# Gated cross-attention blocks: attended-value products and output products in pairs of steps, with four places for VectorE's results

## Chip, cores and metric

One core of one Trainium2 chip runs the whole program. The metric is device time in microseconds (us) of one execution. TensorE (PE in the profile) does the matrix products and loads its stationary operands in separate instructions (PEld); VectorE is DVE, ScalarE is ACT, GpSimd is POOL, and SP issues the DMAs.

## What is computed

Four layers follow one another on 16 sequences of 56 tokens (896 columns, kept as features by tokens). The change is in the last two, which are the same code with different weights (`l` = 0 and 1 here):

```
qn   = layernorm(x, ln_q_g, ln_q_b);  q = qn @ Wq * scale;  k, v = split(media @ Wkv)
out  = softmax(mask(q k^T)) v                      # 16 heads of 64, 1500 media rows
x    = x + tanh(attn_gate) * (out @ Wo)            # INNER = 16*64 = 1024, DIM = 256
h    = layernorm(x, ln_ff_g, ln_ff_b)
x    = x + tanh(ff_gate) * (gelu(h @ W1) @ W2)
```

## The kernel before

Each engine has its own program, written in order by hand, and semaphores join them. In a gated block the kernel first makes the queries, then walks over the 16 sequences and leaves for every head the softmax-weighted media rows in `rows` (not yet multiplied by the value weights, not yet divided by the softmax sums, whose inverses are in `y_den`). Then comes the part that is changed, `projected(l, h, between)`, for h = 0 and h = 1: the two halves of the tokens, 448 columns each.

`projected` has eight steps (XT = 8), each for two heads:

- the attended product, line 2079: for each of the two heads a 128-row by 64-column weight `x_wv` times 448 columns of `rows`; the two heads lie in the two column halves of the array and run side by side. All is f32, and each f32 matmul shows as two records, so one step is four records.
- VectorE, line 1486: takes the step's PSUM bank, multiplies by `y_den`, and writes 128x448 into `XA[:, m % 2, half(h)]`: two places, used in turn.
- the output product, line 2089: two 128x128 weights of `x_wo` (mo = 0, 1) times that place, summed over the eight steps in two PSUM banks; again two records each, so four records a step.

On PE the order is a software pipeline by one step: attended product m, then the call `between[m]` if there is one, then output product m - 1. A wait for VectorE (`emptied`) stands ahead of each output product. The attended products turn through PSUM banks 0 to 3.

For h = 1 there are two calls in `between`: after attended product 1 `forward_mean(l, 0)` (line 1661 in `half_mean`: the layer norm's mean over the features of the first half, four records), and after attended product 3 `half_variance("nf", l, 0)` (line 1667, four records). Between them lie VectorE's subtraction of the mean (`centre`, line 1441, written in VectorE's program behind its steps 0 and 1) and ScalarE's square of the result (line 792), for which `half_variance` waits on PE. Behind `half_variance` come ScalarE's square root (line 796), and on VectorE `inverse_root` in two parts (line 1448) behind steps 4 and 5, and `scale` (lines 1452 and 1455) behind step 6.

After h = 0 VectorE adds the output to `X` (line 1491). After h = 1 PE goes on with `hidden(l, 0)`, whose products need `scale`'s result. SP loads the second block's attention weights once the last output products of block 0 are done.

Of the kernel before, what the change touches and what calls it, by code (L numbers as in the profile page):

```python
# [33 lines left out]
ALU = mybir.AluOpType  # L34
# [7 lines left out]
HT = T // 2  # L42
# [16 lines left out]
XT = INNER // P  # L59
# [137 lines left out]
def half(h):  # L197
    return slice(h * HT, (h + 1) * HT)


def build(nc, a, out):

    ctx = ExitStack()
    with ctx:
        def sb(name, shape, dt=F32):
            return ctx.enter_context(nc.sbuf_tensor(name, shape, dt))
# [4 lines left out]
        def sem(name):  # L211
            if name not in sems:
                sems[name] = ctx.enter_context(nc.semaphore(name))
            return sems[name]
# [16 lines left out]
        XA = sb("XA", [P, KD, T])  # L231
# [156 lines left out]
        def emptied(eng, tag):  # L388

            n, bk, engine, count, old = ev.at[tag]  # L390
            eng.wait_ge(sem("emptied_" + engine), count)

        def take(eng, tag):

            n, bk, engine, count, old = ev.at[tag]
            eng.wait_ge(sem("acc_ready"), n + 1)
            return bank[bk]

        LANDED = 16 * 2

        def entry(eng, col, hi, lo=0):
            return eng.value_load(table[0:1, bass.ds(col, 1)], min_val=lo, max_val=hi)
# [684 lines left out]
        def _(dve):  # L1089
# [3 lines left out]
            V = nc.vector  # L1093
# [8 lines left out]
            def inc_empty(ins):  # L1102
                ins.then_inc(sem("emptied_dve"), 1)
# [112 lines left out]
            by_seq = lambda ap: ap.rearrange("p (b s) -> p b s", b=HB)  # L1216
# [91 lines left out]
            for h in range(2):  # L1308
                src = take(dve, ("cq", h))
# [76 lines left out]
            for h in range(2):  # L1386
                for m in range(MT):
                    r = P if m < MT - 1 else MR
                    g = XN[0:r, m % 2, half(h)]
                    src = take(dve, ("gate", h, m))  # L1390
                    inc_empty(V.tensor_tensor(g, src[0:r, 0:HT], std[0:r, half(h)], ALU.mult))
                    src = take(dve, ("up", h, m))
# [88 lines left out]
            def projected(l, h, between):  # L1481
                dve.wait_ge(sem("x2_inverted"), 2 * ((B + 1) * l + 1 + HB * (h + 1)))
                for m in range(XT):
                    src = take(dve, ("av", l, h, m))
                    inverse = y_den[:, 1 + HB * h:1 + HB * (h + 1), m * S:(m + 1) * S]
                    inc_empty(V.tensor_tensor(by_seq(XA[:, m % 2, half(h)]), by_seq(src[:, 0:HT]), inverse, ALU.mult))
                    if m in between:
                        between[m]()
                for m in range(KD):
                    dve.wait_ge(sem("wo_ready"), 4 * l + 2 * h + m + 1)  # L1490
                    V.scalar_tensor_tensor(X[:, m, half(h)], bank[4 + 2 * h + m][:, 0:HT], gates[:, 2 * l:2 * l + 1],
                                           X[:, m, half(h)], ALU.mult, ALU.add).then_inc(sem("attended"), 1)
                dve.wait_ge(sem("attended"), 4 * l + 2 * h + 2)
# [27 lines left out]
            for l in range(2):  # L1521
# [96 lines left out]
                for g in range(2):  # L1618
                    invert(B, g)
                projected(l, 0, {})  # L1620
                projected(l, 1, {1: lambda: centre("nf", l, 0), 4: lambda: inverse_root("nf", l, 0, 0),
                                 5: lambda: inverse_root("nf", l, 0, 1), 6: lambda: scale("nf", l, 0, 2, 3)})
                norm("nf", l, 1, 2, 3)
# [7 lines left out]
        def _(pe):  # L1631
# [11 lines left out]
            def features(w, m, width=P):  # L1643
                return w[:, m * P:m * P + width]
# [426 lines left out]
                        between[m]()  # L2071

            def projected(l, h, between):
                for m in range(XT + 1):
                    if m < XT:
                        n, bk, engine, count, old = ev.at[("av", l, h, m)]
                        emptied(pe, old)
                        for j in range(2):
                            mm = pe.matmul(bank[bk][HDX * j:HDX * (j + 1), 0:HT],
                                           x_wv[:, (2 * m + j) * HDX:(2 * m + j + 1) * HDX],  # L2080
                                           rows[:, HB * h:HB * (h + 1), 2 * m + j, :], start=True, stop=True)
                        mm.then_inc(sem("acc_ready"), 1)
                    if m in between:
                        between[m]()
                    if m >= 1:
                        k = m - 1
                        emptied(pe, ("av", l, h, k))
                        for mo in range(KD):
                            mm = pe.matmul(bank[4 + 2 * h + mo][:, 0:HT], features(x_wo[:, k], mo),  # L2089
                                           XA[:, k % 2, half(h)], start=(k == 0), stop=(k == XT - 1))  # L2090
                            if k == XT - 1:
                                mm.then_inc(sem("wo_ready"), 1)

# [18 lines left out]
            for l in range(2):  # L2112
# [119 lines left out]
                wait_at(pe, "x2_out", 2 * B * (l + 1) + 2)  # L2232
                wait_at(pe, "x2_den", (B + 1) * (l + 1) + 1)
                projected(l, 0, {})
                projected(l, 1, {1: lambda: forward_mean(l, 0), 3: lambda: half_variance("nf", l, 0)})
                pe.wait_ge(sem("xff_in"), 32 * l + 32)
                hidden(l, 0, {1: lambda: forward_mean(l, 1), 4: lambda: half_variance("nf", l, 1)})
# [50 lines left out]
```

## Time and profile before

| | |
|---|---|
| median of 3 runs | 1500.37 us (1499.33 to 1503.16) |
| profiled execution | 1499.86 us, its span 1498.1 us |
| PE busy | 1414.9 us, 94% |
| VectorE, ScalarE, GpSimd busy | 908.5, 583.7, 554.1 us |
| chain that ended last | PE 84%, DVE 8%, POOL 3% |
| `projected`, block 0, h = 0 and h = 1 | 1038.98 to 1061.23, to 1084.62 us |
| `projected`, block 1, h = 0 and h = 1 | 1394.34 to 1417.84, to 1441.23 us |

The times inside the span count from its start. "Idle before" in a row of the timeline is the time in which that engine did nothing ahead of the instruction, with what ended it. A PE record's duration has the drain of the pipeline in it, so consecutive records overlap: how long a stretch takes is read from starts, or from the chain of work, which counts each piece up to the next.

### The profile page before, as it was taken

How to read it: one execution, taken by the hardware profiler on the slowest of the kernel's cores; microseconds unless marked ns; L12 is line 12 of the kernel's file. 1: busy time of each engine (PE TensorE's matmuls, PEld its weight loads, DVE VectorE, ACT ScalarE, POOL GpSimd, SP SyncE). 2: the span in 40 equal slices, each digit the busy share in tenths (PEclk: the TensorE clock that was granted, in tenths of full speed). 3: DMA queues.
4: the chain of work that ended last, by engine and by line, in shares of the span. 5: the costliest groups of instructions: out<-in, count | busy, mean ns of one | idle time of the engine just before them, and what ended most of it. 6: DMA issues, size and time to landing. Idle time of an engine off the chain costs nothing.

```text
span 1498.1 us, 20649 instructions
## 1 busy us (share of the span) xinstructions
PE 1414.9 (94%) x7850; PEld 738.8 (49%) x7851; DVE 908.5 (61%) x1429; ACT 583.7 (39%) x878; POOL 554.1 (37%) x385
## 2 busy tenths in 40 slices
PE   6979899999999979998989899998999899999998
PEld 3446555555555544445653355554344355555344
DVE  6887766666666607312256688886424678887440
ACT  1263466666666642003433344443133234434131
POOL 1630488888888870000001244450001045542000
PEclk9989999999999999999999999999999999999999
DMA  7001532323232204007550011100032001110000
GB/s 270 1 1 34 148 84 73 89 68 103 55 103 59 57 1 188 0 0 304 200 183 3 12 40 39 39 26 3 1 119 69 0 27 39 47 43 2 2 0 25
DMA packets 45030, 95.73 MB, mean 64 GB/s; under 512 B 6860, under 2 KB 28892, under 8 KB 44908
## 3 DMA queue, kind: packets, MB, share of 16 engines
q1 hardware_dynamic: 44912, 94.21, 20.4%
q8 instruction: 67, 1.10, 0.3%
q14 instruction: 51, 0.42, 0.1%
HBM read 72.04 MB, written 0.97 MB: 49 GB/s over the span
## 4 chain that ended last, share of the span: by engine, by line
PE 84%; DVE 8%; POOL 3%; issue 2%; ACT 2%; DMA 0%; SPq 0%; ACTq 0%; POOLq 0%; DVEq 0%
PE psum L1640 23%; PE psum L2148 10%; PE psum L1881 5%; PE psum L1857 5%; PE psum L1831 4%; PE psum L2089 4%; PE psum L1814 3%; PE psum L2120 3%; PE psum L2140 3%; PE psum L1800 3%; POOL XN L701 3%; PE psum L2143 2%; PE psum L2141 2%; PE psum L2142 2%; DVE WA L1328 2%
## 5 line engine op out<-in xcount | busy, mean ns | idle before, releaser
L1328 DVE TENSOR_REDUCE WA<-psum 112x2 f32<-112x1000 f32 x192 | 229.8, 1200 | 89.9 <-PE psum L1831 89.9
L701 POOL TENSOR_TENSOR XN<-XN,WBZ 125x896 f32<-125x896 f32 x128 | 266.8, 2084 | 16.8 <-POOL XN L701 0.9
L1041 ACT ACTIVATE WA<-psum,y_bias 125x448 f32<-125x448 f32 x192 | 121.2, 634 | 201.8 <-PE psum L2143 200.8
L923 ACT ACTIVATE WBZ<-psum 125x896 f32<-125x896 f32 x192 | 175.5, 915 | 43.9 <-PE psum L1857 33.2
L2148 PE MATMUL psum<-WA,ctxN 125*128 125x448 f32 x384 | 178.7, 548 | 0.9 <-ACT WA L1041 0.7
L732 POOL TENSOR_TENSOR XN<-const,y_max 112x896 bf16<-112x896 f32 x32 | 75.2, 2351 | 263.0 <-DVE y_max L1536 190.7
L1536 DVE CUSTOM_DVE_ANT_0 XA<-psum,WA 112x375 bf16<-112x375 f32 x240 | 125.3, 541 | 46.9 <-PE psum L2120 45.8
L723 POOL TENSOR_SCALAR ctxT<-ctxT 128x375 f32<-128x375 f32 x32 | 56.2, 1756 | 252.4 <-ACT std L796 249.8
L1857 PE MATMUL psum<-R 100*125 100x224 f16 x768 | 110.6, 266 | 0.0
L1549 DVE RECIPROCAL WBZ<-WBZ 128x224 f32<-128x224 f32 x68 | 104.9, 1545 | 0.1
L1857 PEld LDWEIGHTS psum<-R 100*125 100x125 f16 x768 | 78.9, 135 | 28.3 <-issue 25.0
L1640 PE MATMUL psum<-R,WBZ 128*128 128x448 f32 x224 | 88.5, 548 | 2.5 <-ACT R L801 2.5
L2148 PEld LDWEIGHTS psum<-WA,ctxN 125*128 125x128 f32 x384 | 66.9, 190 | 32.0 <-ACT WA L1041 24.7
L1831 PE MATMUL psum<-WA,XB 32*112 32x500 f16 x384 | 79.3, 413 | 2.5 <-DVE WA L1328 2.3
L2120 PE MATMUL psum<-XB,R 128*112 128x375 f16 x240 | 75.7, 335 | 0.0
L2140 PE MATMUL psum<-R,XB 128*125 128x448 f16 x192 | 70.1, 365 | 4.9 <-POOL XN L732 4.9
L1640 PE MATMUL psum<-XA,WA 64*128 64x448 f32 (+1 forms) x216 | 72.4, 573 | 2.1 <-DVE XA L1470 1.9
L2143 PE MATMUL psum<-XN,minusb 112*125 112x448 bf16 x192 | 68.7, 358 | 0.0
L2142 PE MATMUL psum<-R,XB 128*125 128x448 f16 x192 | 68.5, 357 | 0.0
L2141 PE MATMUL psum<-R,XB 128*125 128x448 f16 x192 | 68.4, 356 | 0.0
L1640 PEld LDWEIGHTS psum<-R,WBZ 128*128 128x128 f32 x224 | 40.9, 189 | 50.1 <-issue 44.7
L805 ACT ACTIVATE R<-psum 128x448 f16<-128x448 f32 x64 | 31.3, 542 | 79.2 <-PE psum L1640 79.2
(254 smaller groups left out, 2344.9 us busy)
## 6 DMA issues: line engine op xcount, KB each, us to landing
R<-WA SPq DMA_DIRECT2D x192, 93.8 KB, 2.2
WA<-in_ctxT SPq DMA_DIRECT2D x14, 750.0 KB, 4.2
ctxT<-in_ctxT SPq DMA_DIRECT2D x11, 750.0 KB, 4.0
ctxN<-in_ctx SPq DMA_DIRECT2D x32, 192.0 KB, 2.5
ctxT<-in_ctxT SPq DMA_DIRECT2D x32, 187.5 KB, 2.4
R<-in_ctx SPq DMA_DIRECT2D x7, 768.0 KB, 8.3
R<-in_ctxT SPq DMA_DIRECT2D x7, 750.0 KB, 6.9
WA<-in_ctx SPq DMA_DIRECT2D x6, 768.0 KB, 6.8
```

The costliest lines, as they stand in the source:

```text
L701: nc.gpsimd.tensor_tensor(z_sum[b % 2][0:TK, :], first[0:TK, :], z_p[t % 4][0:TK, :], ALU.add)\
L923: nc.scalar.activation(z_p[t % 4][0:TK, :].rearrange("p (k n) -> p k n", k=2), psum[0:TK, s:s + 2, 0:2 * GC], ACT.Exp, scale=float(CHD0) * ...
L1041: nc.scalar.activation(y_pT[t][0:TK, g * HALF:(g + 1) * HALF], bank[2 + u % 3][0:TK, 0:HALF], ACT.Exp, bias=y_bias[0:TK, bass.ds(b * NT + ...
L1328: V.tensor_reduce(z_mx[0:PR, r:r + 3:2, c], psum[0:PR, lo:lo + 2, 0:PC], AX_X, ALU.max)\
L1536: V.tensor_tensor_reduce(y_masked[0:PR, j % 2, 0:CK], bank[j % 2][0:PR, 0:CK], y_mask[0:PR, s, 0:CK], 1.0, -3e38, ALU.add, ALU.max, y_max[ ...
L1549: V.reciprocal(part, part).then_inc(sem("x2_inverted"), 1)
L1640: mm = pe.matmul(bank[bk][0:w.shape[-1], 0:HT], w, m, start=(i == 0), stop=(i == len(parts) - 1))
L1831: mm = pe.matmul(bank[lo + j][0:PR, 0:PC], z_dh[at, b, 2 * (i % 2):2 * (i % 2) + 2, :].rearrange("p h s -> p (h s)"), z_kh[b % 2][at, c * ...
L1857: mm = pe.matmul(bank[2 * (t % 2) + g // 2][0:TK, g % 2 * GC:(g % 2 + 1) * GC], KS[0:KR, b % 2, g, t * TK:(t + 1) * TK], QS[0:KR, g, b, :] ...
L2120: return pe.matmul(bank[j % 2][0:PR, 0:CK], y_q[:, b, 0, j * PR:(j + 1) * PR], y_k[:, s, 0, 0:CK], start=True, stop=True)
L2140: pe.matmul(dst, y_k[:, s, 0, at], q[0], start=True, stop=False)
L2148: return pe.matmul(bank[5 + g][:, 0:HALF], ctxN[s][0:TK, t, :], y_pT[t][0:TK, g * HALF:(g + 1) * HALF], start=(t == 0), stop=(t == KT - 1))
```

## The change

On PE the steps go in pairs: attended products 0 and 1, then 2 and 3, then output products 0 and 1, then attended products 4 and 5, output products 2 and 3, attended 6 and 7, output 4 and 5, output 6 and 7. The calls in `between` stay behind the attended product with their number, and so stand now ahead of the output products of their pair: `forward_mean` between attended products 1 and 2, `half_variance` between attended product 3 and output product 0. VectorE's results go to four places, `XA`'s two parts in either half of the tokens; its order of work and all other programs are as they were. The number of instructions, of waits and of DMAs is unchanged.

```diff
+        def attended_at(m, h):
+            return XA[:, m % 2, half(h if m % 4 < 2 else 1 - h)]
+
@@ VectorE, projected
-                    inc_empty(V.tensor_tensor(by_seq(XA[:, m % 2, half(h)]), by_seq(src[:, 0:HT]), inverse, ALU.mult))
+                    inc_empty(V.tensor_tensor(by_seq(attended_at(m, h)), by_seq(src[:, 0:HT]), inverse, ALU.mult))
@@ TensorE, projected
-                for m in range(XT + 1):
-                    if m < XT:
+                for g in range(XT // 2 + 1):
+                    for m in range(2 * g, min(2 * g + 2, XT)):
                         n, bk, engine, count, old = ev.at[("av", l, h, m)]
                         emptied(pe, old)
...
                         mm.then_inc(sem("acc_ready"), 1)
-                    if m in between:
-                        between[m]()
-                    if m >= 1:
-                        k = m - 1
+                        if m in between:
+                            between[m]()
+                    for k in range(max(2 * g - 2, 0), 2 * g):
                         emptied(pe, ("av", l, h, k))
                         for mo in range(KD):
                             mm = pe.matmul(bank[4 + 2 * h + mo][:, 0:HT], features(x_wo[:, k], mo),
-                                           XA[:, k % 2, half(h)], start=(k == 0), stop=(k == XT - 1))
+                                           attended_at(k, h), start=(k == 0), stop=(k == XT - 1))
```

## Rows read from the trace of the kernel before

**Rows 1.** The page: busy time of each engine, and the chain's shares by engine.

```profile
PE 1414.9 (94%) x7850; PEld 738.8 (49%) x7851; DVE 908.5 (61%) x1429; ACT 583.7 (39%) x878; POOL 554.1 (37%) x385
...
PE 84%; DVE 8%; POOL 3%; issue 2%; ACT 2%; DMA 0%; SPq 0%; ACTq 0%; POOLq 0%; DVEq 0%
```

**Rows 2.** Chain in order of time, block 0, `projected`: start, us up to the next, what.

```profile
1044.18 0.90 PE psum L2079 x4
1045.08 1.70 PE psum L2089 x4
...
1058.10 3.20 PE psum L2089 x8
1061.30 1.65 PE psum L2079 x8
1062.95 1.70 PE psum L1661 x4
...
1081.58 3.20 PE psum L2089 x8
```

**Rows 3.** Timeline, weight loads: start, us, engine, line, form, count, idle before.

```profile
1043.26 0.19 PEld L2089 LDWEIGHTS psum<-XA,WA 128*128 128x128 f32 x1 [0.19 <-issue]
1044.10 0.20 PEld L2079 LDWEIGHTS psum<-R,WA 128*64 128x64 f32 x4 [0.65 <-issue]
```

**Rows 4.** Timeline, PE ahead of `projected`, and the first output product of either block.

```profile
1037.24 0.97 PE L2156 MATMUL psum<-WA,ones 125*64 125x448 f32 x4 [2.52 <-issue]
...
1042.40 1.77 PE L2089 MATMUL psum<-XA,WA 128*128 128x448 f32 x4 [0.26 <-DVE XA L1486]
...
1397.77 3.02 PE L2089 MATMUL psum<-XA,WA 128*128 128x448 f32 x4 [0.18 <-DVE XA L1486]
```

**Rows 5.** Timeline, mean to variance: block 0's `nf`, and an earlier norm.

```profile
1062.88 1.77 PE L1661 MATMUL psum<-X,const 128*128 128x448 f32 x4
...
1064.69 1.15 DVE L1441 TENSOR_TENSOR XN<-X,psum 128x448 f32<-128x448 f32 x2 [1.07 <-PE psum L1661]
...
1065.88 0.95 ACT L792 ACTIVATE XB<-XN 128x896 f32<-128x896 f32 x1 [27.21 <-DVE XN L1441]
...
776.96 0.95 ACT L792 ACTIVATE XB<-XN 128x896 f32<-128x896 f32 x1 [7.79 <-DVE XN L1441]
...
777.97 2.28 PE L1667 MATMUL psum<-XB,const 128*128 128x448 f32 x4 [2.06 <-ACT XB L792]
```

**Rows 6.** Timeline, VectorE in the second half of block 0.

```profile
1076.49 0.62 DVE L1486 TENSOR_TENSOR XA<-psum,WBZ 128x448 f32<-128x448 f32 x1 [0.59 <-PE psum L2079]
...
1077.03 1.54 DVE L1448 RECIPROCAL std<-std 128x224 f32<-128x224 f32 x1
...
1079.64 1.15 DVE L1452 TENSOR_TENSOR XN<-XN,std 128x448 f32<-128x448 f32 x2
...
1080.82 0.94 DVE L1455 TENSOR_SCALAR XN<-XN,vec 128x448 f32<-128x448 f32 x2
```

**Rows 7.** Timeline, block 1's attention weights and the queries that use them; a PE wait there.

```profile
1087.32 0.43 SPq L471 DMA_DIRECT2D WA<-in_x_wo  x1
...
1140.54 1.67 PE L1640 MATMUL psum<-XN,WA 128*128 128x448 f32 x4
...
1158.33 1.45 PE L1640 MATMUL psum<-XA,WA 64*128 64x448 f32 x4 [0.99 <-DVE XA L1470]
```

**Rows 8.** Windows: stretch, length, busy us of PE, PEld, DVE, ACT, POOL; granted clock; DMA share; GB/s.

```profile
1038.00:1039.00 1.00, 0.24 (x4) 0.06 (x2) 0.71 (x2) 0.66 (x1) 0.00 (x0) 0.76 0.00 0
...
1041.00:1042.00 1.00, 1.00 (x4) 0.00 (x0) 1.00 (x2) 0.00 (x0) 0.00 (x0) 0.54 0.00 0
...
1140.00:1180.00 40.00, 38.46 (x111) 15.35 (x110) 27.09 (x44) 13.70 (x26) 5.09 (x6) 1.00 0.20 65
...
1392.00:1394.00 2.00, 0.97 (x4) 0.23 (x4) 0.39 (x1) 1.28 (x1) 0.00 (x0) 0.87 0.06 16
...
1400.00:1402.00 2.00, 2.00 (x7) 0.49 (x6) 0.26 (x1) 0.00 (x0) 0.00 (x0) 0.92 0.00 0
```

## The prediction

> **What bounds the kernel now.** I read the page first: PE is busy 94% of the span and holds 84% of the chain that ended last [rows 1]. So time taken off PE's own sequence is time off the end, unless something else then comes last. Next I read the chain in order of time through `projected`, to see which pieces of PE's sequence are longer than their work [rows 2], then the timeline for what the weight loads do between these pieces [rows 3] and for PE's waits [rows 4], then the path from mean to variance, which the change shifts against PE [rows 5], VectorE's load in the same stretch [rows 6], what follows the block [rows 7], and the granted clock [rows 8].
>
> The chain shows PE with hardly a wait in `projected`: attended products and output products alternate, and each piece hands over to the next. What is lost is lost at the hand-overs. Eight records of output products take 3.20 us and four take 1.70, so one record more costs (3.20 - 1.70) / 4 = 0.375 us, and four would be 1.50: a run of the 128-column form carries 0.20 us on top. Eight records of attended products take 1.65 us and four take 0.90; two heads run side by side, so a step is two slots of 0.375, and a run carries 0.15 us on top [rows 2]. Inside a run a weight load of 0.19 us starts 0.19 us after the one before it, while matmuls go on; at the change of form the next load starts only after 0.65 us without one, when the last matmul is nearly out [rows 3]. So each change of form costs, and one attended run with one output run costs 0.35 us beyond its work. A whole step is 2.60 us, of which 2.25 is work.
>
> **Part 1: fewer changes of form.** Before, in h = 0, PE goes attended 0 and 1, output 0, attended 2, output 1, and so on to attended 7, output 6 and 7: seven attended runs and seven output runs. After, it goes attended 0 to 3, output 0 and 1, attended 4 and 5, output 2 and 3, attended 6 and 7, output 4 to 7: three and three. Four pairs of runs fewer, 4 x 0.35 = 1.40 us. In h = 1 the mean (line 1661, 1.70 us) and the variance are of the output product's form [rows 2]. Before, they stand beside an output product and add no run: again seven and seven. After, the mean is a run of its own between attended 1 and 2; the rest is attended 2 and 3, variance with output 0 and 1, attended 4 and 5, output 2 and 3, attended 6 and 7, output 4 to 7: four and four. Three pairs fewer, 1.05 us. Both blocks: 2 x (1.40 + 1.05) = 4.90 us. Pairs have been seen at this price: eight output records at 3.20, eight attended at 1.65 [rows 2]. Within a pair a wait for VectorE stands before each output product, as it does before output 7 now, in the run of eight with nothing lost.
>
> **Part 2: the first wait.** In block 0 the first output product waits 0.26 us for VectorE, in block 1 0.18 us [rows 4]: VectorE is still inverting the last sequence's sums when attended 0 and 1 are done. After, attended 2 and 3 lie in between, 1.5 us of work at least, and cover it. 0.44 us saved, no less than nothing and no more than that, since nothing else is waited for there.
>
> **Part 3: the variance comes earlier for PE.** This is the cost. Before, output 0, attended 2, output 1 and attended 3 lie between mean and variance; after, only attended 2 and 3. The mean starts at 1062.88 and its run takes 1.70; the two attended steps take 1.65, so PE is at the variance at 1062.88 + 1.70 + 1.65 = 1066.23. VectorE's subtraction starts when the mean is out, 1064.69, and lasts 1.15; the square starts at 1065.88 and lasts 0.95, to 1066.83. From the end of such a square to PE's first matmul behind it an earlier norm shows 777.97 - (776.96 + 0.95) = 0.06 us [rows 5]. So PE starts at 1066.89: it waits 0.66 us, and output products 0 and 1, whose inputs are ready, are queued behind that wait. The drain of the attended run lies inside the wait, and I have charged it in the 1.65. Neither end of this path moves: VectorE's subtraction is written behind its steps 0 and 1 and ahead of 2 and 3, and the square is the next thing on ScalarE. Two blocks: 2 x 0.66 = 1.32 us. As bounds I take 0.4 us a block (a subtraction that could start as the mean's last columns come out) and 1.0 us (as much as PE's longest wait for VectorE in the next stage, 0.99 [rows 7]); the rows for every piece are at hand, so I take 0.66.
>
> **Part 4: what VectorE, now in pairs, has to do in time.** Attended 4 and 5 now come together, as do 6 and 7, and between them VectorE has two inversions of 1.54 us and the scaling of 1.15 + 0.94 us besides its steps of 0.62 us [rows 6]. From 1066.89: variance and two output products 4.70, so attended 4 starts at 1071.59; attended pair 1.65; output 2 and 3 from 1073.24 for 3.20; attended 6 and 7 from 1076.44, out at about 1077.4 and 1078.2; output 4 from 1078.09, a product each 1.5 us, so output 7 from 1082.6. VectorE takes step 4 at 1072.6, inverts, takes 5, inverts to 1077.0, takes 6 at 1077.4, scales to about 1080.2 and has step 7 by 1080.9. Output 7 needs it at 1082.6: 1.7 us in hand, the least of the eight. So no new wait there. The hand-over to `hidden` needs the scaling, done 4 us before. With that cover gone the price would be whatever exceeds the 1.7 us.
>
> **Part 5: places and queues, at nothing.** The four places are the same instruction with another address. A place is written again only after the output product that read it has gone by on PE, since VectorE waits for an attended product that PE issues behind it; no wait is added. Nothing changes on SP or POOL. Block 1's attention weights are issued by 1087.32 and first used at 1140.54 [rows 7]: that cover of 53 us hides their move by some 2 us. What follows on the other engines is started from PE's results, and so moves along.
>
> **The sum.** 4.90 + 0.44 - 1.32 = 4.02 us less. The profiled execution took 1499.86 us, of which 1498.1 are the span and 1.76 lie around it; it would be 1495.8. The median of the runs is 0.51 us above that execution, so I put the forecast at 1500.37 - 4.0 = 1496.4 us, 0.27% less. About 0.3%, 4.5 us, is what a measurement of this kernel can tell from no change, so the forecast falls just inside "the same".
>
> **What can move it: the clock.** Ahead of `projected` PE stands for 2.52 us in block 0 [rows 4], and the granted clock then falls to 1.2 GHz (0.5 of full): from within 1038 to 1039 until near the end of 1041 to 1042 in block 0, some 3.4 us; in block 1 from within 1392 to 1394 until early in 1400 to 1402, some 6.8 us, by the shares 0.76, 0.54, 0.87 and 0.92 [rows 8]. The same work before it had two lengths. PE works at half pace there, so a stretch shorter by 3.4 us gives back up to 1.7 us. Block 1 now starts some 2 us earlier in the run and may meet either length.
>
> **Rivals.**
> - The clock is kinder: block 1's low stretch is as short as block 0's. 1496.4 - 1.7 = 1494.7 us. For it: the rows show both lengths. Against: nothing in the change shortens it.
> - The clock is harsher: block 0's stretch is as long as block 1's. 1496.4 + 1.7 = 1498.1 us. By the same rows.
> - The hand-over costs stay, because they come with every weight load and not with the change of form. Then Part 1 vanishes and 1500.37 - 0.44 + 1.32 = 1501.3 us. Against: loads inside a run start every 0.375 us while matmuls go on, and runs of eight show the lower price [rows 2, 3]. The Trainium skill ("TensorE: Matmul & The Clock Gate", section "The mechanism") says that a weight load overlaps matmuls in flight only when its row group differs. Both forms here use all 128 rows, so by that rule no load would run ahead in a pair either, and the time would be the 1501.3 us just worked out. By that rule, the trace does not agree: the loads of one run share all rows and do run beside its matmuls.
> - Slower: the new wait at the variance makes the granted clock fall. At the longer stretch seen, 6.8 us, PE loses 3.4 us in each block: 1496.4 + 6.8 = 1503.2 us. It decides from the point at which one wait of this size is enough; beyond 8.5 us of half pace per block it would be over 0.3% slower. Against: a wait of 0.99 us in the next stage left the clock at 1.00 through 1140 to 1180 [rows 7, 8], and ahead of `projected` it fell after PE had stood for 2.52 us [rows 4].
>
> **How the numbers follow.** The forecast gets 0.59, the kinder clock 0.20, the harsher 0.12, hand-over costs that stay 0.05, the slower case 0.04. A third of the forecast's own cases lie past 4.5 us (it is 0.5 us from that edge, and the median of three runs moves by as much), so faster is 0.20 + 0.20 = 0.40; slower by over 0.3% is a part of the last two, 0.03; the same is 0.57. The range takes both clock cases with the bounds of Part 3 (0.5 to 0.7 us): 1494.7 - 0.7 = 1494.0 to 1498.1 + 0.7 = 1498.8.
>
> **What would show it.** In the chain: attended runs of 16, 8 and 8 records and output runs at 0.375 us a record plus 0.20; a single wait of about 0.66 us ahead of line 1667, ended by line 792, in each block; no wait at lines 2089 for line 1486; h = 0 of block 0 some 1.7 us shorter, h = 1 some 0.4 us. The prediction is wrong if the hand-over keeps its price within pairs, if VectorE is late for an output product, or if the clock falls inside `projected`.

## The result and the profile after

The changed kernel takes 1497.01 us (median of 11 runs, 1493.3 to 1498.9), the kernel before beside it 1501.02 us (11 runs, 1496.78 to 1503.69). The ratio is 0.9974, 95% interval [0.9963, 0.9985]: 0.26% less, about 3.9 us (0.0026 x 1501). The forecast was 4.0 us.

Line numbers move by two or three: the attended product is line 2082 in the changed kernel, the output product 2091, the mean 1664, the variance 1670, VectorE's step 1489, its subtraction 1444, the square 795.

First the page of the changed kernel: span, busy time, chain by engine. These answer to [rows 1]; the shares are the same, PE has 3.8 us less of modelled busy time.

```profile
span 1495.2 us, 20649 instructions
...
PE 1411.1 (94%) x7850; PEld 741.9 (50%) x7851; DVE 908.1 (61%) x1429; ACT 583.7 (39%) x878; POOL 554.2 (37%) x385
...
PE 84%; DVE 8%; POOL 3%; issue 2%; ACT 2%; DMA 0%; SPq 0%; POOLq 0%; ACTq 0%; DVEq 0%
```

Then its chain in order of time through `projected` in block 0 (start, us up to the next, what), against [rows 2].

```profile
1040.18 4.90 PE psum L2082 x16
1045.08 3.20 PE psum L2091 x8
1048.28 1.65 PE psum L2082 x8
...
1054.79 6.21 PE psum L2091 x16
...
1062.66 1.72 PE psum L1664 x4
...
1064.40 1.16 DVE XN L1444 x2
...
1065.58 0.96 ACT XB L795
...
1066.59 1.77 PE psum L1670 x4
1068.36 3.01 PE psum L2091 x8
```

Runs of 8 and 16 records have taken the place of runs of 4: 16 output records take 6.21 us, which is 16 x 0.375 + 0.20, the price that a run of 8 showed before. Between the mean and the variance the chain leaves PE: it goes through VectorE's subtraction and ScalarE's square, so PE waits there.

The timeline of the changed kernel gives that wait, and VectorE's last step against the last output run.

```profile
1066.59 1.77 PE L1670 MATMUL psum<-XB,const 128*128 128x448 f32 x4 [0.57 <-ACT XB L795]
...
1077.81 6.28 PE L2091 MATMUL psum<-XA,WA 128*128 128x448 f32 x16
...
1079.82 0.62 DVE L1489 TENSOR_TENSOR XA<-psum,WBZ 128x448 f32<-128x448 f32 x1
```

PE waits 0.57 us by the record's modelled end. VectorE's step 7 is done at 1080.44; output product 7 starts behind twelve records of the last run, by an estimate from their price at 1077.81 + 12 x 0.375 + 0.1 = 1082.4. So some 2.0 us are in hand and no output product waits for VectorE.

The windows show the granted clock in the heads of both blocks and in h = 1 of block 0 (the clock is the figure ahead of the last two).

```profile
1040.00:1041.00 1.00, 0.82 (x4) 0.37 (x6) 0.96 (x2) 0.00 (x0) 0.00 (x0) 0.59 0.00 0
...
1043.00:1044.00 1.00, 1.00 (x6) 0.42 (x4) 1.00 (x3) 0.00 (x0) 0.00 (x0) 0.71 0.00 0
...
1061.00:1085.00 24.00, 23.43 (x76) 9.90 (x76) 12.91 (x19) 4.15 (x4) 0.00 (x0) 1.00 0.00 0
```
```profile
1395.00:1396.00 1.00, 1.00 (x6) 0.48 (x4) 1.00 (x1) 0.00 (x0) 0.00 (x0) 0.58 0.00 0
...
1398.00:1399.00 1.00, 1.00 (x7) 0.34 (x4) 0.69 (x2) 0.00 (x0) 0.00 (x0) 0.71 0.00 0
```

Each block has one low stretch of some 3.4 us. Before, block 1's was some 6.8 us [rows 8]. By the shares, block 0's low stretch begins at about 1040.18, with the first attended product; before, it began at about 1038.52, some 0.5 us ahead of it. Through the new wait of 0.57 us the clock is 1.00.

Where the span's 2.9 us went, from the starts of the same instructions in both traces:

| piece | before | changed | difference |
|---|---|---|---|
| up to the first attended product, block 0 | 1038.98 | 1040.18 | +1.20 |
| h = 0, block 0 | 22.25 | 20.75 | -1.50 |
| h = 1, block 0 | 23.39 | 22.99 | -0.40 |
| from there to block 1's first scores | 106.78 | 106.75 | -0.03 |
| walk of block 1 | 202.94 | 203.95 | +1.01 |
| h = 0, block 1 | 23.50 | 20.79 | -2.71 |
| h = 1, block 1 | 23.39 | 22.98 | -0.41 |
| to the end | 56.87 | 56.81 | -0.06 |

The first row holds nothing that was changed. The walk's +1.01 goes with a longer low clock at its start: from 1190 to 1205 the granted clock is 0.54, 0.50 and 0.60 in three windows of 5 us, before 0.71, 0.84 and 0.77. The -2.71 holds the shorter low stretch of this execution. The four halves of `projected` are the change, with the clock in two of them; in the rest the clock's +1.01 and the unexplained +1.20 hide part of what they gained.

### The profile page after: what moved, and what is told of

It reads as the page before. It is cut to its first block, busy times and chain, and to the rows that moved or that the text cites. A ratio compares the mean times of both kernels' runs of the same rounds, so it can differ in the third digit from the quotient of the medians.

```text
span 1495.2 us, 20649 instructions
## 1 busy us (share of the span) xinstructions
PE 1411.1 (94%) x7850; PEld 741.9 (50%) x7851; DVE 908.1 (61%) x1429; ACT 583.7 (39%) x878; POOL 554.2 (37%) x385
## 4 chain that ended last, share of the span: by engine, by line
PE 84%; DVE 8%; POOL 3%; issue 2%; ACT 2%; DMA 0%; SPq 0%; POOLq 0%; ACTq 0%; DVEq 0%
PE psum L1643 23%; PE psum L2150 10%; PE psum L1884 5%; PE psum L1860 5%; PE psum L1834 4%; PE psum L2091 3%; PE psum L1817 3%; PE psum L2122 3%; PE psum L2142 3%; PE psum L1803 3%; POOL XN L704 3%; PE psum L2145 2%; PE psum L2144 2%; PE psum L2143 2%; DVE WA L1331 2%
```

## The experiments

The theory: pairing saves changes of form on PE, 0.35 us for each pair of runs, and gives back the variance's wait. The rivals: the hand-over costs whatever the form; the four places do part of it; VectorE is late instead; the new wait lowers the clock. A half of `projected` can be read in each profile to 0.05 us, from the start of its first attended product to that of the next half's, or of `hidden`'s first product; the whole kernel's time has an interval of about 0.3%. So each kernel is read by both. All halves, in us:

| kernel | h = 0, blocks 0 and 1 | h = 1, blocks 0 and 1 | ratio to before |
|---|---|---|---|
| before | 22.25, 23.50 | 23.39, 23.39 | |
| changed | 20.75, 20.79 | 22.99, 22.98 | 0.9974 [0.9963, 0.9985] |
| changed again (e8) | 20.49, 20.69 | 22.99, 22.99 | 0.9974 [0.9962, 0.9985] |
| one form, single steps (e1) | 21.35, 20.24 | 21.05, 21.05 | 0.9941 [0.9926, 0.9956] |
| one form, pairs (e2) | 19.81, 19.80 | 22.04, 22.04 | 0.9955 [0.9939, 0.9970] |
| variance late (e3) | 22.07, 20.78 | 22.35, 22.34 | 0.9969 [0.9957, 0.9980] |
| four places alone (e4) | 22.26, 22.25 | 23.39, 23.39 | 1.0005 [0.9995, 1.0015] |
| variance early (e5) | 20.68, 20.78 | 26.48, 26.48 | 1.0017 [1.0006, 1.0027] |
| fours (e6) | 21.73, 20.44 | 21.99, 21.99 | 0.9960 [0.9944, 0.9976] |
| fours, variance last (e7) | 20.27, 20.45 | 22.84, 22.84 | 0.9961 [0.9947, 0.9974] |
| changed, spare products ahead (e9) | 19.36, 19.36 | 22.98, 22.98 | 0.9948 [0.9932, 0.9964] |
| fours, spare products ahead (e10) | 19.01, 19.01 | 22.00, 22.00 | 0.9930 [0.9915, 0.9946] |

### One form throughout (e1, e2)

In either order of steps the attended product takes one 128-column weight. The second head's rows are left out, so a step has half the attended records and weight loads, in the same two slots of 0.375 us:

```diff
-                        for j in range(2):
-                            mm = pe.matmul(bank[bk][HDX * j:HDX * (j + 1), 0:HT],
-                                           x_wv[:, (2 * m + j) * HDX:(2 * m + j + 1) * HDX],
-                                           rows[:, HB * h:HB * (h + 1), 2 * m + j, :], start=True, stop=True)
+                        mm = pe.matmul(bank[bk][:, 0:HT], x_wv[:, 2 * m * HDX:2 * (m + 1) * HDX],
+                                       rows[:, HB * h:HB * (h + 1), 2 * m, :], start=True, stop=True)
```

> The kernel before, in its single steps, with the attended product as one 128-column weight over the rows of the step's first head; the second head's rows are left out, so this kernel leaves out part of the computation. The work on TensorE is the same two slots of 0.375 us a step, but the form never changes. Theory (the hand-over costs because the form changes between 128x64 and 128x128): a step falls from 2.60 to 2.25 us, each half of projected loses 7 x 0.35 = 2.45 us (h = 1 from 23.39 to about 20.9 us), and the time falls by about 9.8 us, to 0.9935 of before. Rival (the hand-over costs whatever the form, through the waits for VectorE or the change of operand): step and time stay, 1.000.

> The changed kernel with the same edit: one form throughout, the second head's rows left out. Theory (pairing saves changes of form and nothing else): pairing now saves nothing but the first wait of 0.18 to 0.26 us, and the variance's wait grows to about 1.0 us since PE reaches it sooner; h = 1 is about 1.0 us longer than in the single-step kernel of one form, and the time is about 1.6 us above that kernel's. Rival (the price comes at every hand-over, whatever the form): pairs are about 4 us faster than single steps here too.

The timeline of PE in the single-step kernel, from the first attended products of h = 1 to the first product of `hidden`:

```profile
1062.10 1.67 PE L2078 MATMUL psum<-R,WA 128*128 128x448 f32 x4
...
1066.61 0.92 PE L2078 MATMUL psum<-R,WA 128*128 128x448 f32 x2
1067.36 1.67 PE L2087 MATMUL psum<-XA,WA 128*128 128x448 f32 x4
1068.87 0.92 PE L2078 MATMUL psum<-R,WA 128*128 128x448 f32 x2
...
1083.15 3.17 PE L1640 MATMUL psum<-XN,WBZ 128*128 128x448 f32 x8
```

The same stretch with pairs:

```profile
1060.48 1.67 PE L2081 MATMUL psum<-R,WA 128*128 128x448 f32 x4
...
1063.49 1.67 PE L2081 MATMUL psum<-R,WA 128*128 128x448 f32 x4
1065.88 1.77 PE L1670 MATMUL psum<-XB,const 128*128 128x448 f32 x4 [0.72 <-ACT XB L795]
...
1082.52 3.17 PE L1643 MATMUL psum<-XN,WBZ 128*128 128x448 f32 x8
```

The weight loads of the single-step kernel, at the turn from output to attended:

```profile
1068.12 0.19 PEld L2087 LDWEIGHTS psum<-XA,WA 128*128 128x128 f32 x1 [0.19 <-issue]
1068.49 0.19 PEld L2078 LDWEIGHTS psum<-R,WA 128*128 128x128 f32 x1 [0.19 <-issue]
```

With one form a step takes 2.26 us (1066.61 to 1068.87), its work and nothing more, although the waits for VectorE and the turns from one operand to the other are all still there; at the turn the weight load starts after 0.19 us without one, where that pause was 0.65 us with two forms [rows 3]. h = 1 falls by 23.39 - 21.05 = 2.34 us over seven pairs of runs, 0.33 us a pair, where the estimate was 0.35. And with one form pairing is worth nothing in h = 1: it is 0.99 us longer than in single steps, by the wait at the variance, whose idle time is 0.72 us by the modelled end of the record before it. In h = 0 pairs are still shorter, 19.81 against 20.24 us in block 1, since in single steps output 0 waits for VectorE. The rival that the hand-over costs whatever the form falls. These two kernels take away the change of form together with half of the attended records; the same price comes out below with the computation whole (e3, e6). The Trainium skill says that changing the tiling mode drains TensorE ("TensorEngine Tiling (Array Packing)", section "Key Properties"); that agrees with these two kernels, at 0.33 us for the way there and back between 128x128 and 128x64.

### Four places alone (e4)

```diff
-                    inc_empty(V.tensor_tensor(by_seq(XA[:, m % 2, half(h)]), by_seq(src[:, 0:HT]), inverse, ALU.mult))
+                    inc_empty(V.tensor_tensor(by_seq(attended_at(m, h)), by_seq(src[:, 0:HT]), inverse, ALU.mult))
...
-                                           XA[:, k % 2, half(h)], start=(k == 0), stop=(k == XT - 1))
+                                           attended_at(k, h), start=(k == 0), stop=(k == XT - 1))
```

> The kernel before, in single steps, with the four places for VectorE's results alone. Theory: an address and nothing else; h = 0 of block 0 stays near 22.25 us, h = 1 near 23.39 us, the time at 1.000 of before. Rival: VectorE writing beside the place that TensorE reads cost time before, and four places alone give part of the gain, over 0.5 us in each half.

22.26 and 22.25 us in h = 0, 23.39 in h = 1, ratio 1.0005: the places by themselves do nothing. This execution also shows block 1 with a short low stretch in the order of before, at 22.25 us. So where the low stretch is short the change is worth 22.25 - 20.75 = 1.50 and 22.25 - 20.79 = 1.46 us in h = 0, and the rest of block 1's 2.71 is the clock.

The first output product in either block of this kernel:

```profile
1041.87 1.77 PE L2092 MATMUL psum<-XA,WA 128*128 128x448 f32 x4 [0.18 <-DVE XA L1489]
...
1397.51 1.77 PE L2092 MATMUL psum<-XA,WA 128*128 128x448 f32 x4 [0.34 <-DVE XA L1489]
```

Both start 3.43 us behind the stage's first product (1038.44 and 1394.08), as in the kernel before (1042.40 - 1038.98, 1397.77 - 1394.34): in single steps VectorE's inversions, and not PE, set output 0.

### The variance, later and earlier (e3, e5)

In e3 `projected` takes a second table of calls, which stand behind the output products of a pair; e5 uses `between` alone.

```diff
-                projected(l, 1, {1: lambda: forward_mean(l, 0), 3: lambda: half_variance("nf", l, 0)})
+                projected(l, 1, {1: lambda: forward_mean(l, 0)}, {1: lambda: half_variance("nf", l, 0)})   # e3: behind output 1
+                projected(l, 1, {1: lambda: (forward_mean(l, 0), half_variance("nf", l, 0))})              # e5: behind the mean
```

> The changed kernel with the call of half_variance moved behind output products 0 and 1. Theory: the wait of 0.57 us at the variance goes in both blocks and nothing takes its place, as the square root still ends before attended product 4 is out; h = 1 falls from 22.99 to about 22.4 us, the time by 1.2 us against the changed kernel, to about 0.9966 of before. Rival: the later square root makes VectorE late for output product 7, which then waits, and h = 1 stays near 23.0 us.

> The changed kernel with half_variance called straight behind forward_mean, ahead of attended product 2: the wait for the square is four times as long, as nothing lies between. Theory (a wait costs its length and the granted clock stays): PE waits about 2.3 us there, h = 1 grows from 22.99 to about 24.85 us with the clock at 1.00, the time by 3.7 us against the changed kernel, to about 1500.7. Rival (a wait ahead of the variance makes the clock fall to half): a stretch of half clock follows the wait, and h = 1 is longer by a further 1.7 to 3.4 us.

PE's timeline with the variance late, h = 1 of block 0:

```profile
1062.77 1.72 PE L2082 MATMUL psum<-R,WA 128*64 128x448 f32 x8
...
1067.78 3.27 PE L2091 MATMUL psum<-XA,WA 128*128 128x448 f32 x8
1070.89 1.67 PE L1670 MATMUL psum<-XB,const 128*128 128x448 f32 x4
...
1085.12 3.17 PE L1643 MATMUL psum<-XN,WBZ 128*128 128x448 f32 x8
```

No idle time is left in front of line 1670 and none appears behind it. h = 1 is 22.35 us, 0.64 less than in the changed kernel: that is what the variance's wait cost, where Part 3 of the prediction had 0.66. Against the kernel before it has three pairs of runs less and no new wait: 23.39 - 22.35 = 1.04 us, 0.35 a pair. The whole time does not tell the two kernels apart (0.9969 and 0.9974 with intervals of 0.0011 to either side); this execution drew the longer low stretch in block 0 besides, 22.07 against 20.78 us in block 1.

With the variance early, PE's timeline and the windows behind the wait:

```profile
1067.18 2.57 PE L1670 MATMUL psum<-XB,const 128*128 128x448 f32 x4 [2.22 <-ACT XB L795]
1069.68 2.56 PE L2082 MATMUL psum<-R,WA 128*64 128x448 f32 x8
```
```profile
1067.00:1068.00 1.00, 0.82 (x2) 0.49 (x3) 0.00 (x0) 0.98 (x2) 0.00 (x0) 1.00 0.00 0
1068.00:1069.00 1.00, 1.00 (x3) 0.34 (x1) 0.00 (x0) 0.43 (x1) 0.00 (x0) 0.50 0.00 0
...
1072.00:1073.00 1.00, 1.00 (x4) 0.49 (x3) 0.75 (x2) 0.00 (x0) 0.00 (x0) 1.00 0.00 0
```

Here my theory missed. The wait is 2.22 us, as long as expected, but the granted clock falls to 0.50 after it, though PE was busy on both sides, and comes back between 1071 and 1072. h = 1 is 26.48 us in both blocks, 1.63 above the 24.85 that the wait alone would give, and the kernel is slower than before, 1.0017. Its median lies 7.3 us above the changed kernel's beside it, and the halves give 2 x (26.48 - 22.99) = 7.0, so it is not this execution alone. So the slower rival's mechanism is real; it does not act at 0.57 us (clock 1.00 from 1061 to 1085 in the changed kernel) and acts at 2.22 us in both blocks. Where between them it starts was not tried, and the length of the wait alone does not decide it. In the kernel before, the earlier norm's wait of 2.06 us, at 777.97 [rows 5], is followed by the low clock, and a longer one, at 688.93, is not; in e10's execution it is the other way round for the same two waits (2.06 us with 1.00 behind it, 3.55 us with 0.50). What lets the clock fall was not found. The rows of the kernel before:

```profile
688.93 2.75 PE L1988 MATMUL psum<-WA,XA 128*64 128x375 f32 x16 [3.55 <-ACT WBZ L980]
```
```profile
689.00:691.00 2.00, 2.00 (x14) 1.14 (x16) 0.00 (x0) 0.00 (x0) 0.00 (x0) 1.00 1.02 417
...
780.00:781.00 1.00, 1.00 (x4) 0.89 (x3) 0.05 (x1) 0.63 (x1) 0.00 (x0) 0.50 0.93 324
```

### Fours (e6, e7)

Attended 0 to 3, output 0 to 3, attended 4 to 7, output 4 to 7: two pairs of runs in place of three in h = 0. In e6 the variance stands behind output 1, and VectorE inverts both parts of the roots behind its step 3; in e7 the variance stands behind output 3 and VectorE's order is untouched.

```diff
-                for g in range(XT // 2 + 1):
-                    for m in range(2 * g, min(2 * g + 2, XT)):
+                for g in range(2):
+                    for m in range(4 * g, 4 * g + 4):
...
-                    for k in range(max(2 * g - 2, 0), 2 * g):
+                    for k in range(4 * g, 4 * g + 4):
```

> Steps in fours: attended 0 to 3, output 0 to 3, attended 4 to 7, output 4 to 7; the variance stands behind output 1, and VectorE inverts the roots behind its step 3 in place of steps 4 and 5. Theory (each pair of runs saved is worth 0.35 us, and the variance's wait goes): h = 0 of block 0 is 20.4 us where the low clock is as short as in the changed kernel, h = 1 about 21.95 us; 2.8 us less than the changed kernel, about 1494.2 us, 0.9955 of before. Rival (VectorE, served in fours, is late for output products): a wait for line 1486's results at output 4 to 7 gives back a good part, over 0.5 us in each half.

> Fours as in the kernel beside it, with the variance behind output 3 and VectorE's order as in the changed kernel (roots inverted behind steps 4 and 5). Theory: VectorE needs about 7.7 us from the moment attended 4 is out, and PE reaches output 7 in about 6.9: a wait of about 1 us at output 7 in each block, h = 1 about 23.0 us against 21.95 in the kernel beside it, the time 2 us above it. Rival (VectorE has enough in hand whatever the order): no wait at output 7, h = 1 about 21.95 us.

PE's timeline in e6, h = 1 of block 0, and in e7 the last outputs:

```profile
1062.99 1.72 PE L2083 MATMUL psum<-R,WA 128*64 128x448 f32 x8
...
1075.71 3.23 PE L2083 MATMUL psum<-R,WA 128*64 128x448 f32 x16
1078.87 6.28 PE L2092 MATMUL psum<-XA,WA 128*128 128x448 f32 x16
1084.98 3.17 PE L1644 MATMUL psum<-XN,WBZ 128*128 128x448 f32 x8
```
```profile
1076.13 4.78 PE L2091 MATMUL psum<-XA,WA 128*128 128x448 f32 x12
1081.48 1.77 PE L2091 MATMUL psum<-XA,WA 128*128 128x448 f32 x4 [0.57 <-DVE XA L1489]
```

e6 has 21.99 us in h = 1 (expected 21.95) and 20.44 in h = 0 with the short low stretch (expected 20.4); against e3, one pair of runs less is worth 22.35 - 21.99 = 0.36 us. In e7 VectorE is late for output 7, by 0.57 us of idle time, and h = 1 is 22.84, 0.85 above e6: the wait that the prediction's Part 4 excluded for pairs does come once VectorE's work is bunched, near the 1 us expected. In the whole time e6 and e7 can't be told apart (0.9960 and 0.9961), and neither can e6 and the changed kernel beside them: 1.5 us between their medians, where 2.8 was expected.

> The changed kernel once more beside the others, for a second interval: 0.9974 of before; h = 0 of a block 20.8 us where the low clock is short, up to about 22 us where it is long, h = 1 22.99 us in both blocks.

Beside these kernels the changed one gave 0.9974 once more. h = 0 is short in both blocks, but block 1's low stretch was a long one that began ahead of the stage, which starts at 1395.77. The windows, with 0.50 in those between:

```profile
1392.00:1394.00 2.00, 0.75 (x2) 0.33 (x4) 0.00 (x0) 0.84 (x1) 0.00 (x0) 0.56 0.06 16
...
1398.00:1400.00 2.00, 2.00 (x10) 0.85 (x8) 1.80 (x4) 0.00 (x0) 0.00 (x0) 0.74 0.01 4
```

By the shares it lasts from 1392.2 to 1399.0, and 3.3 us of it lie in the stage.

### Spare products ahead of the stage (e9, e10)

The low stretch at the head of `projected` was the largest term that the prediction could not fix. At the end of each walk's last step, where `nxt` and `several` are false, both kernels issue six spare products; e9 is the changed kernel, e10 the fours of e6.

```diff
                     values(4)
                     values(5)
+                    if not nxt and not several:
+                        warm(0, 6)
```

> The changed kernel with six spare products (224 columns, f32, into a free bank) at the end of each walk's last step, so that TensorE works through the 2.66 us in which it stood ahead of projected; their results are used nowhere. Theory (the low clock at the head of projected comes from that standing, and costs half of the stretch): the granted clock stays at 1.00 through the head, h = 0 falls from 20.8 us (short stretch) or about 22 us (long) to about 19.5 us in both blocks, held by VectorE's inversions ahead of output 0; the time falls by 2.6 to 5 us against the changed kernel, to about 0.995 of before. Rival (the standing is code loading that waits for TensorE to finish, or the clock falls anyway): the spare products only push the stage back by their 2.25 us each, the clock falls as before, and the time is 4 us above the changed kernel.

> The kernel of fours (variance behind output 1, inversions behind step 3) with the same six spare products. Theory: both gains add, h = 0 about 19.1 us with a wait for VectorE at output 0, h = 1 21.99 us; the time about 0.993 to 0.994 of before, 4 to 5 us below the changed kernel. Rival: as beside it, the spare products cost their own time.

PE's timeline in e9, from the spare products (line 1891) to the second half, and a window of its head:

```profile
1035.63 2.44 PE L1891 MATMUL psum<-const 128*128 128x224 f32 x12
1038.43 0.97 PE L2158 MATMUL psum<-WA,ones 125*64 125x448 f32 x4 [0.37 <-issue]
1040.17 3.23 PE L2082 MATMUL psum<-R,WA 128*64 128x448 f32 x16 [0.76 <-issue]
1043.60 3.27 PE L2091 MATMUL psum<-XA,WA 128*128 128x448 f32 x8 [0.20 <-DVE XA L1489]
...
1059.53 1.72 PE L2082 MATMUL psum<-R,WA 128*64 128x448 f32 x8
```
```profile
1040.00:1042.00 2.00, 1.83 (x10) 0.92 (x12) 1.97 (x3) 0.00 (x0) 0.00 (x0) 1.00 0.00 0
```

The spare products lie in the time in which PE stood: idle ahead of line 2158 is 0.37 us, where it was 2.66 in the changed kernel, and `projected` starts at 1040.17, where it was 1040.18. The clock stays at 1.00, h = 0 is 19.36 us in both blocks, and only 0.20 us are left waiting, for VectorE's inversions: output 0 starts 3.43 us behind the stage, as in the order of before. The kernel takes 1493.74 us, ratio 0.9948. The rival, that the spare products only push the stage back, falls. With fours as well h = 0 is 19.01 and the kernel takes 1490.33 us, 0.9930 [0.9915, 0.9946]: this version beats both kernels.

## Why the prediction came out

**Part 1, changes of form: right.** The runs are 16, 8, 8 and 8, 8, 16 records, as counted. The price was put at 0.35 us a pair of runs; e1 gives 0.33, e3 against before 0.35, e6 against e3 0.36. The rival that it stays with every hand-over is gone by e1 and e2. The Trainium skill's rule beside that rival ("TensorE: Matmul & The Clock Gate", section "The mechanism": a weight load overlaps matmuls only when its row group differs) is not what this chip shows: the 16 output records of a run all load 128 rows, and take 6.21 us at 0.375 each.

**Part 2, the first wait: the wait went, the gain was mis-sized.** The wait for VectorE ahead of output 0 is gone, but h = 0 gained 1.50 us where 1.40 + 0.26 was forecast. The wait itself went at its full worth, since the clock was back at about 1041.9, before it began (0.26 us ahead of 1042.40) [rows 4, 8]. What Part 2 left out is that VectorE held output 0 until 3.43 us into the stage, so that half clock before that point cost the old order nothing: e4 has 3.41 us of it in one block and 2.79 in the other, and 22.26 and 22.25 us in h = 0. With four attended products ahead of output 0 every microsecond at half clock costs half of itself. Their run of 16 records took 1045.01 - 1040.18 = 4.83 us, 1.68 above the 3.15 of its work and price at full clock, where the run of 8 lost 3.16 - 1.65 = 1.51 before, since the low stretch began with the stage and not some 0.5 us ahead of it. In e8's block 0 it began some 0.5 us ahead again, and h = 0 gained 22.25 - 20.49 = 1.76. That the forecast of h = 0 came as near as it did is in part luck with where the low stretch fell.

**Part 3, the variance's wait: right.** 0.66 us forecast, 0.64 measured by taking it away (e3), the record's own idle time 0.57. h = 1 gained 0.40 and 0.41 us, forecast 1.05 - 0.66 = 0.39.

**Part 4, VectorE in time: right for pairs.** Step 7 was 2.0 us ahead of output 7, 1.7 forecast. e7 shows the limit from the other side.

**Part 5, places and queues: right.** Four places alone do nothing (e4), and what follows block 0 takes 106.75 us where it took 106.78.

**The sum.** With short low stretches the four halves gained 1.50 + 0.40 + 1.46 + 0.41 = 3.77 us, forecast 4.02; the runs say 3.9, and 0.9985 to 0.9963 is 2.3 to 5.6 us. An interval that wide doesn't test the terms; the halves do.

**The clock: right in kind, mis-sized.** The low stretch at the head was some 3.4 or some 6.8 us long in these traces, but what it costs goes by how much of it lies inside the stage. The time at half clock inside h = 0, worked out from windows of 0.5 us, for blocks 0 and 1:

| kernel | us at half clock in h = 0 | h = 0 | h = 0 less half of that time |
|---|---|---|---|
| before | 2.95, 5.99 | 22.25, 23.50 | |
| four places (e4) | 3.41, 2.79 | 22.26, 22.25 | |
| changed | 3.41, 3.41 | 20.75, 20.79 | 19.05, 19.09 |
| changed again (e8) | 2.89, 3.28 | 20.49, 20.69 | 19.05, 19.05 |
| variance late (e3) | 6.05, 3.41 | 22.07, 20.78 | 19.05, 19.08 |
| variance early (e5) | 3.27, 3.41 | 20.68, 20.78 | 19.05, 19.08 |
| fours (e6) | 6.07, 3.41 | 21.73, 20.44 | 18.70, 18.74 |
| fours, variance last (e7) | 3.13, 3.49 | 20.27, 20.45 | 18.71, 18.71 |

In pairs and fours half of that time is the whole difference between heads, to 0.04 us, and what is left is the work and the changes of form: 8 x 2.25 + 3 x 0.35 = 19.05 us, and 18.70 with two pairs of runs. In single steps only what lies behind the first 3.43 us counts: (5.99 - 3.43) / 2 = 1.28 us, where block 1 lost 23.50 - 22.25 = 1.25. So a long stretch cost 1.25 to 1.29 us more than a short one (e3 and e6: 1.29), and not up to 1.7. In the order of before one of four heads had a long one (before and e4), in pairs and fours without spare products four of twelve (block 0 of e3 and e6; block 1 of e7 and e8, where it began over 3 us ahead of the stage). What decides its length and its start was not found.

The slower rival was rightly small at this wait, but the evidence given against it, a wait of 0.99 us, was far from the 2.22 us at which e5 shows it, and the prediction's own rows held a nearer one: the wait of 2.06 us ahead of line 1667, with the clock at 0.50 behind it.

## What to carry to other kernels

When PE alternates between two array forms, count the runs and not the instructions: here each way there and back cost a third of a microsecond, about a sixth of a step's 2.25 us of work. When work is regrouped, look at what else is hung on the old order: the variance came 0.64 us too early, and moving one call took that back. And look at the head of a stage: spare products in the time in which PE stood gave a further gain of the size of the change itself (e9). The two belong together: by an estimate from the 3.43 us at which VectorE lets output 0 go, spare products in the order of before would gain nothing where the low stretch is short; that was not run.

## What was not expected

With a wait of 2.22 us in a busy stretch the granted clock halved for over 3 us behind it (e5), 1.63 us on top of the wait, while after a wait of 3.55 us elsewhere it stayed at 1.00. And PE's standing of 2.5 to 3.2 us ahead of `projected`, for which the profile shows no engine that it waits for, could be filled with products queued before it, without `projected` starting later (e9). What PE stands for there was not found.
